# Packing the causal diagonal blocks of an attention layer into full 512-column tiles

## The edit

The diagonal of a chunk becomes a step of its own for the first block, one step that holds the second block (384 columns) and the fourth (128 columns) side by side, and a half of a step that two chunks share for their third blocks (256 columns each). A group has 34 steps, all of them 512 columns wide. One mask instruction of GpSimd covers both masked blocks of a tile. A chunk is projected in 8 units of full width (2 transposes, 2 of q, 2 of k, 2 of v with two row blocks each), the places of units, rotations, loads and stores are set anew, and the x of a later chunk is asked for at step 29 of the group two before it. The rotation of GpSimd waits for the low parts of the one before it. Ahead of the first step, VectorE normalises the first later chunk before it works out the score bound.

```diff
+class Part:
+    def __init__(self, c, kb, at, off, width):
+        self.c, self.kb = c, kb
+        self.columns, self.queries = slice(at, at + width), slice(off, off + width)
+        self.tokens = slice(c * CH + off, c * CH + off + width)
+        self.keys = slice(kb * P, (kb + 1) * P)
+
+class Step:
+    def __init__(self, g, *parts):
+        self.g, self.parts = g, parts
+        self.masked = [p.columns.start // P for p in parts if p.kb >= p.c * TT]
...
+    def full(c):
+        return [Step(g, Part(c, kb, 0, 0, CH)) for kb in range(c * TT)]
+
+    def first(c):
+        return Step(g, Part(c, c * TT, 0, 0, CH))
+
+    def second_and_fourth(c):
+        return Step(g, Part(c, c * TT + 1, 0, P, 3 * P), Part(c, c * TT + 3, 3 * P, 3 * P, P))
+
+    def third(*pair):
+        return Step(g, *(Part(c, c * TT + 2, 2 * P * i, 2 * P, 2 * P) for i, c in enumerate(pair)))
+
+    def alternate(diagonal, blocks):
+        for i, block in enumerate(blocks):
+            order.extend(diagonal[i:i + 1])
+            order.append(block)
...
+            alternate(ending, full(1))
+            alternate([first(1), second_and_fourth(1), third(1, 2)], full(2))
+            alternate([first(2), second_and_fourth(2)], full(3)[:2])
+            alternate([first(0), third(0, 3), second_and_fourth(0)], full(3)[2:])
+        ending = [first(3), second_and_fourth(3)]
...
-TURN, Q, K, V = 0, 2, 6, 10
-UNITS = 14
-FIRST_UNITS_AT = (5, 7, 9, 12, 14, 17, 23, 25, 27, 29, 31, 33, 35, 38)
-UNITS_AT = (2, 4, 6, 9, 11, 13, 18, 20, 22, 24, 29, 31, 33, 37)
-FIRST_Q_ROTATED_AT, Q_ROTATED_AT, K_ROTATED_AT = 20, 16, 36
+Q, K, V = 2, 4, 6
+UNITS = 8
+FIRST_UNITS_AT = (4, 6, 9, 10, 15, 18, 22, 29)
+UNITS_AT = (1, 4, 6, 9, 14, 17, 23, 29)
+Q_ROTATED_AT, K_ROTATED_AT = 12, 27
+STEPS = 34
...
@@ sync
-                if at == 5 and g + 1 < LATER:
-                    sp.wait_ge(f_xn_ready, g + 1)
-                    load_x(AHEAD + g + 1, x_sb[0], f_x_loaded)
-                if at == 11 and g >= 1:
+                if at == 5 and g >= 1:
                     store_chunk(NC * g - 1)
                     if g + 1 < GROUPS:
                         load_group(g + 1)
...
+                if at == 29 and g + 2 < LATER:
+                    load_later(g + 2)
@@ tensor, scores(m)
-                off = first_column(c, kb)
-                for side in range(SIDES):
-                    of = slice(side * ROWS, side * ROWS + R * HD)
-                    mm = pe.matmul(scores_slot(m)[:, side, off:CH], k_sb[g % 2][of, m % PAIRS, kb * P:(kb + 1) * P],
-                                   q_sb[g % 2][of, m % PAIRS, c * CH + off:(c + 1) * CH], start=True, stop=True)
+                for part in parts:
+                    for side in range(SIDES):
+                        of = slice(side * ROWS, side * ROWS + R * HD)
+                        mm = pe.matmul(scores_slot(m)[:, side, part.columns], k_sb[g % 2][of, pair, part.keys],
+                                       q_sb[g % 2][of, pair, part.tokens], start=True, stop=True)
@@ tensor, unit(i, kind)
-                    half_chunk, t = divmod((kind - Q) % TT, KD)
-                    mm = qk_column(to[:, 0:CH // 2], (kind - Q) // TT * KD + t, 0,
-                                   slice(half_chunk * CH // 2, (half_chunk + 1) * CH // 2))
+                    mm = qk_column(to[:, 0, :], kind - Q, 0)
                 else:
-                    mm = v_rows(to[:, 0:D], kind - V, 0)
+                    for t in range(2):
+                        mm = v_rows(to[:, 0, t * D:(t + 1) * D], 2 * (kind - V) + t, 0)
@@ scalar
-                off = first_column(c, kb)
-                nc.scalar.activation(probs[m % PB][:, :, off:CH], scores_slot(m)[:, :, off:CH], ACT.Exp,
-                                     scale=1.0 / HD).then_inc(probs_ready, 1)
+                nc.scalar.activation(probs[m % PB][:], scores_slot(m), ACT.Exp, scale=1.0 / HD).then_inc(probs_ready, 1)
@@ gpsimd
-                        nc.gpsimd.tensor_tensor(probs[m % PB][:, :, off:off + P], probs[m % PB][:, :, off:off + P],
-                                                tri_sb[:], ALU.mult).then_inc(probs_masked, 1)
+            def masks(n):
+                for m in (2 * n, 2 * n + 1):
+                    pool.wait_ge(probs_ready, m + 1)
+                    blocks = probs[m % PB][:].rearrange("p s (b q) -> p s b q", q=P)
+                    first, last = steps[n].masked[0], steps[n].masked[-1]
+                    of = blocks[:, :, first:last + 1:max(last - first, 1), :]
+                    nc.gpsimd.tensor_tensor(of, of, tri_sb[:].unsqueeze(2).to_broadcast([P, 2, len(steps[n].masked), P]),
+                                            ALU.mult).then_inc(probs_masked, 1)
```

More of the change, by code:

```diff
@@ L38 @@
 GROUPS = B * NG
-STEPS = TT * NC * (NC + 1) // 2
 KEPT = 83968
@@ L252, in root @@
         nc.gpsimd.tensor_tensor(self.cent_s[:], self.cent_n[:], self.cent_half[:], ALU.pow).then_inc(self.cent_rooted, 1)
-def step_order():
[L259 to L263, removed]
+class Part:
[4 more added lines that the diff above has]
+        self.keys = slice(kb * P, (kb + 1) * P)
@@ new lines @@
+class Step:
+    def __init__(self, g, *parts):
+        self.g, self.parts = g, parts
+        self.masked = [p.columns.start // P for p in parts if p.kb >= p.c * TT]
+def step_order():
+    order = []
+    def full(c):
[10 more added lines that the diff above has]
+            order.append(block)
+    ending = []
@@ L265, in step_order @@
     for g in range(GROUPS):
-        full = [[(g, c, kb) for kb in range(c * TT)] for c in range(NC)]
-        diagonal = [[(g, c, c * TT + t) for t in range(TT)] for c in range(NC)]
         if g == 0:
-            alternate(full[1], diagonal[0])
-        else:
[L271 to L279, removed]
@@ L280, in step_order @@
-        ending = diagonal[3]
+            order.append(full(1)[0])
+            alternate([first(0), second_and_fourth(0), third(0, 1)], full(1)[1:])
+            alternate([first(1), second_and_fourth(1)], full(2))
+            alternate([first(2), second_and_fourth(2), third(2, 3)], full(3))
+        else:
+            alternate(ending, full(1))
+            alternate([first(1), second_and_fourth(1), third(1, 2)], full(2))
+            alternate([first(2), second_and_fourth(2)], full(3)[:2])
+            alternate([first(0), third(0, 3), second_and_fourth(0)], full(3)[2:])
@@ L290 @@
+MISSING = 2
 LATER = NCH - AHEAD
-RING_PLACE = 1
 def unit_beside(n):
@@ L301, in place @@
 def place(n):
-    return (n + TT) // STEPS, (n + TT) % STEPS
+    return (n + MISSING) // STEPS, (n + MISSING) % STEPS
 def ring_order(steps):
@@ L313, in ring_order @@
             i, kind = unit_beside(n)
-            entries.insert(RING_PLACE, (False, i * UNITS + kind))
+            entries.insert(1, (False, i * UNITS + kind))
         ring.extend(entry for entry in entries if not entry[0] or entry[1] < 2 * len(steps))
@@ L438, in attend @@
     first_of, last_of = {}, {}
-    for n, (g, c, kb) in enumerate(steps):
-        first_of.setdefault((g, c), n)
-        last_of[g, c] = n
+    for n, step in enumerate(steps):
+        for part in step.parts:
+            first_of.setdefault((step.g, part.c), n)
+            last_of[step.g, part.c] = n
     finished = sorted(last_of, key=last_of.get)
-    finished_at = {last_of[x]: z for z, x in enumerate(finished)}
+    finished_at = {last_of[chunk]: z for z, chunk in enumerate(finished)}
     group_end = [max(last_of[g, c] for c in range(NC)) for g in range(GROUPS)]
-    on_diagonal = [kb >= c * TT for _, c, kb in steps]
     masks_by = [0]
-    for diagonal in on_diagonal:
-        masks_by.append(masks_by[-1] + 2 * diagonal)
+    for step in steps:
+        masks_by.append(masks_by[-1] + 2 * bool(step.masked))
     half, freed_by = {}, {}
     holder = [None, None]
[L452 to L457, removed]
+    for n, step in enumerate(steps):
+        for part in step.parts:
+            chunk = step.g, part.c
+            if first_of[chunk] == n:
+                k = [y is None or last_of[y] < n for y in holder].index(True)
+                half[chunk] = k
+                freed_by[chunk] = 0 if holder[k] is None else finished.index(holder[k]) + 1
+                holder[k] = chunk
     ring = ring_order(steps)
@@ L523, in _ @@
                 u = n % 2
-                if n + 2 == AHEAD:
-                    sp.wait_ge(xn_ready, done(n + 1))
+                for later in ((n + 3, n + 4) if n == 0 else (n + 4,)):
+                    if later < AHEAD:
+                        sp.wait_ge(xn_ready, done(later - 2))
+                        load_x(later, x_sb[later % 2], x_loaded[later % 2])
+                if n + 3 == AHEAD:
+                    sp.wait_ge(xn_ready, done(AHEAD - 1))
                     load_x(AHEAD, x_sb[0], f_x_loaded)
-                if n + 3 < AHEAD:
-                    sp.wait_ge(xn_ready, done(n + 1))
-                    load_x(n + 3, x_sb[1 - u], x_loaded[1 - u])
                 if n == 4:
```

(120 more changed lines are left out.)

8 lines of the change are left out of this document (1 added, 7 removed).

## What the kernel has to compute

```python
q = (x @ Wq.T).reshape(b, n, H, HD).transpose(0, 2, 1, 3)
k = (x @ Wk.T).reshape(b, n, H, HD).transpose(0, 2, 1, 3)
v = (x @ Wv.T).reshape(b, n, H, HD).transpose(0, 2, 1, 3)
q = _rope(q)
k = _rope(k)
add_mask = jnp.where(i[:, None] >= i[None, :], 0.0, NEG).astype(x.dtype)
scores = jnp.einsum('bhqd,bhkd->bhqk', q, k) * SCALE + add_mask
attn = jax.nn.softmax(scores, axis=-1)
out = jnp.einsum('bhqk,bhkd->bhqd', attn, v)
out = out.transpose(0, 2, 1, 3).reshape(b, n, H * HD)
return out @ Wo.T + bo
...
x = x + _L0_attn_ref(_layernorm(x, axis=-1), ...)
x = x + _L0_ffn_ref(_layernorm(x, axis=-1), ...)
```

## Where the time went without the edit

| what | value |
| --- | --- |
| median of three runs | 1763.01 us |
| the profiled execution | 1759.55 us, span 1757.8 us |
| TensorE busy (whole span) | 1658.9 us, 94% |
| ScalarE busy | 1349.7 us, 77% |
| GpSimd busy | 829.8 us, 47% |
| VectorE busy | 769.9 us, 44% |
| first exponential | at 85.95 us |
| last step's outputs | at 1240.48 us |

### One profiled run, no edit

How to read it: one execution, slowest core, us unless ns; L and a number is a source line. 1 busy time by engine, 2 the same in 40 slices (tenths; PEclk the granted TensorE clock), 3 DMA queues, 4 the chain that set the end, 5 groups by cost and what they waited for, 6 DMA issues and landing times. The chain is left out here.

```text
span 1757.8 us, 33275 instructions
## 1 busy us (share of the span) xinstructions
PE 1658.9 (94%) x12079; PEld 887.8 (51%) x12079; DVE 769.9 (44%) x1888; ACT 1349.7 (77%) x1748; POOL 829.8 (47%) x836
## 2 busy tenths in 40 slices
PE   6699999999999999999999999999499999999998
PEld 5533333334343333433333333333278888888887
DVE  6532232333324323333311212111268787878787
ACT  4477888888888888888889999999356565556553
POOL 3543444544445444445543333333355656565552
PEclk9889999999999999999999999999699999999999
DMA  5995736647274573735648536420301111121201
GB/s 177 264 207 155 126 85 112 119 125 127 80 128 100 109 125 115 130 87 106 112 121 137 87 62 106 64 50 10 102 1 60 49 49 58 38 69 36 72 12 37
DMA packets 82485, 167.27 MB, mean 95 GB/s; under 512 B 10572, under 2 KB 39412, under 8 KB 74676
## 3 DMA queue, kind: packets, MB, share of 16 engines
q1 hardware_dynamic: 82356, 165.57, 42.6%
HBM read 98.41 MB, written 67.11 MB: 94 GB/s over the span
## 5 line engine op out<-in xcount | busy, mean ns | idle before, releaser
L827 ACT ACTIVATE b_probs<-bank 128x1024 f32<-128x1024 f32 (+3 forms) x1280 | 1034.2, 933 | 118.4 <-PE bank L690 114.3
L893 POOL TENSOR_TENSOR b_probs<-b_probs,b_tri 128x256 f32<-128x256 f32 x512 | 369.3, 737 | 595.4 <-ACT b_probs L827 595.2
L710 PE MATMUL bank<-b_probs,b_v 128*32 128x512 f32 (+3 forms) x5120 | 602.9, 543 | 1.1 <-POOL b_probs L893 1.1
L690 PE MATMUL bank<-b_q,b_k 48*128 48x512 f32 (+3 forms) x2560 | 481.5, 435 | 32.1 <-ACT b_probs L827 15.4
L690 PEld LDWEIGHTS bank<-b_q,b_k 48*128 48x128 f32 x2560 | 214.9, 185 | 454.3 <-ACT b_probs L827 269.6
L1561 POOL TENSOR_TENSOR c_hid<-c_hid 128x512 fp32r<-128x512 f32 x128 | 165.5, 1294 | 195.2 <-ACT c_hid L1508 195.1
L1703 DVE SCALAR_TENSOR_TENSOR c_acc<-bank,c_gates,c_acc 128x256 f32<-128x256 f32 x448 | 191.9, 475 | 67.5 <-PE bank L1416 67.5
L1505 ACT ACTIVATE c_hid<-bank,c_b 128x512 f32<-128x512 f32 x128 | 88.3, 690 | 170.4 <-PE bank L1405 169.8
L1405 PE MATMUL bank<-c_xnT,c_w 128*128 128x512 f32 x768 | 203.9, 402 | 7.9 <-DVE c_xnT L1603 7.9
L1416 PE MATMUL bank<-c_w,c_hid 128*128 128x256 f32 x1536 | 209.0, 285 | 0.0
L1416 PEld LDWEIGHTS bank<-c_w,c_hid 128*128 128x128 f32 x1536 | 195.2, 188 | 10.1 <-issue 3.1
(11 more groups left out here) (131 smaller groups left out, 1176.1 us busy)
## 6 DMA issues: line engine op xcount, KB each, us to landing
parts_dram<-a_parts SPq DMA_DIRECT2D x64, 512.0 KB, 7.2
b_q<-parts_dram SPq DMA_DIRECT2D x90, 256.0 KB, 9.0
b_k<-parts_dram SPq DMA_DIRECT2D x90, 256.0 KB, 18.7
v_dram<-a_v SPq DMA_DIRECT2D x16, 1024.0 KB, 4.6
b_v<-v_dram SPq DMA_DIRECT2D x15, 1024.0 KB, 24.8
a_x<-x SPq DMA_DIRECT2D x16, 512.0 KB, 5.8
att_dram<-b_on SPq DMA_DIRECT2D x256, 32.0 KB, 1.8
c_att_sb<-att_dram SPq DMA_DIRECT2D x16, 512.0 KB, 4.5
```

Source lines behind the costliest of these rows:

```text
L690: mm = pe.matmul(scores_slot(m)[:, side, off:CH], k_sb[g % 2][of, m % PAIRS, kb * P:(kb + 1) * P], q_sb[g % 2][of, m % PAIRS, c * CH + off ...
L710: mm = pe.matmul(bank[2 * HD * j:2 * HD * (j + 1), 6 + half[g, c], off:CH], v_heads[g % 2][:, kb, j, :], probs[(2 * n + j // 2) % PB][:, j ...
L827: nc.scalar.activation(probs[m % PB][:, :, off:CH], scores_slot(m)[:, :, off:CH], ACT.Exp, scale=1.0 / HD).then_inc(probs_ready, 1)
L893: nc.gpsimd.tensor_tensor(probs[m % PB][:, :, off:off + P], probs[m % PB][:, :, off:off + P], tri_sb[:], ALU.mult).then_inc(probs_masked, 1)
```

## Forecast, written ahead of the run

The prediction took TensorE as the limit in eleven early groups and ScalarE in five late ones. From 1763 us it took 9 us late and 33 us early, giving 1721 us, range 1701 to 1744.

## On the chip

Faster: a run takes 4.6% less time than it did.

The changed kernel takes 1680.45 us (median of four runs, 1679.32 to 1682.61) against 1761.68 us before (four runs): a ratio of 0.9543, 95% interval 0.9523 to 0.9564. The profiled execution took 1679.83 us, span 1678.0 us.

What follows compares the result with a forecast made beforehand.

Steps and rivals of the forecast that it cites:

- TensorE limits the early groups: Early stage, later chunks being projected: TensorE busy 98.20 us of 100, ScalarE 87.39, exponentials waiting for scores.
- Early gain of 3 us per group: Eleven groups while later chunks are projected: wider projections, fewer slot visits and fewer wait rounds save 33 us in all.
- 1.3 us for wider q and k projections: Early groups, TensorE: 48 projections of 256 columns become 24 of 512, 7.8 us become 6.5 per group.
- estimate of 1.7 us: Early groups: six of fourteen visits to three score slots and six rounds of waits between scores and outputs go.
- Late gain of 1.8 us per group, 9 us: Five groups after the projections, ScalarE the limit: 12 fewer exponentials per group, about 0.15 us fixed part each.
- GpSimd's masks cost nothing: Masks of two blocks take up to twice 0.737 us, but outputs lag one step, so no loss was counted.
- the other side: Masked pairs delay outputs 1.0 us at six steps of sixteen groups: 96 us exposed, 1817 us; slower chance 0.04.
- 0.89 for faster: Whole kernel: chance of being faster by over 0.5%, beside 0.07 for within 0.5% and 0.04 for slower.

## Afterwards

### Why the prediction was wrong in size and right in direction

The cause of the outcome is TensorE's time per group in the early stage, while later chunks are projected (eleven groups; the five behind them are the late stage). Before, an early group took 75.06 us; with the exponentials cut to half their columns, so that ScalarE no longer mattered, it still took 71.71, with TensorE busy 493.94 of 500 us. The change brought these to 69.73 and 67.47. Eleven such groups at 5.33 us are 58.7 of the 79.8 us by which the span fell. The prediction had 42 us in all and stopped at 1721 us; the kernel took 1680.45, below the range of 1701 to 1744.

- **TensorE limits the early groups.** Right. It is the reading of 98.20 of 100 us busy beside ScalarE's 87.39, and the halved exponentials confirm it: 71.71 of 75.06 us remain.
- **Early gain of 3 us per group.** This is the term that failed, 33 us for 58.7. It had 1.3 us for wider q and k projections and an estimate of 1.7 us for six fewer visits of projection units to the ring of slots and six fewer steps. The first is right by busy times, as it was worked out (7.8 to 6.6 us), and 0.9 us by the distances between starts. With halved exponentials, the late groups, which have no units, fell by 2.03 us: that is packing. The rest of the early fall, 2.21 us, is the units: 0.9 for q and k, 0.4 for v, and 0.9 in which TensorE no longer waits for VectorE to read the units of transposes. Another 1.1 us came from the wait between ScalarE and TensorE above that floor (3.35 us before, 2.26 after). So the estimate of 1.7 us stood for about 4.4.

  What was not read from the trace is the fixed cost of a batch. A batch is the matmuls that TensorE runs for scores before it turns to outputs, or for outputs before it turns to scores. A step's outputs cost 0.15 us plus 0.21 per 128 columns, so a 128-column batch takes 0.36 us, and scores of 128 columns take 0.37 where 512 take 0.66. Six steps fewer at about 0.35 us each were in the timeline to be counted. The Trainium skill says in "TensorE: Matmul & The Clock Gate", section "Step-by-step: what each phase is for", that the drain of one matmul overlaps the fill of the next. The trace agrees within a packed batch: 384 and 128 columns together take the 1.00 us of one 512-column batch. The 0.15 us comes once for each turn between scores and outputs; what in the turn takes it, no run shows.
- **The preamble.** The sum had no term for it, and this failed too. The diff also moved the loads of x ahead of the stores at the start. Before, VectorE waited 6.03 us for that load and TensorE 4.51, and the granted clock at 40 to 70 us was 0.89. With the loads moved alone that clock was 1.00, as it is after the change, and the kernel before took 1748.00 us instead of 1759.61, and in the changed kernel the first exponential's table load stands at 75.22 us instead of 84.66, 9.4 us of the gain.
- **Late gain of 1.8 us per group, 9 us.** Near in size, 63.85 to 62.39 or 7.3 us over five groups, but in part by luck. The prediction took 0.15 us as the fixed part of an exponential, from busy times, and had twelve of them go. By the distances between starts at 950 to 1150 us, exponentials of 1,024 columns follow each other every 0.907 us before and those of 768 columns every 0.691: 0.216 us per 256 columns, which leaves 0.04 us fixed, or 0.5 us for twelve. The rest went elsewhere. The eight of 256 columns in a group came every 0.427 us, 0.17 us more than that slope gives them, 1.3 us per group that the change removed; what they waited for, no run shows. Part of it was given back: after the change those of 1,024 columns come every 0.917 us. The Trainium skill, "ScalarE: Activation LUTs", section "What ACT_TABLE_LOAD costs", has 186 ns plus 0.833 ns per column for an instruction with immediate scale and bias, of which 93 ns overlap with its neighbour: as an estimate from that page, 93 ns per instruction, or 1.1 us per group. The trace has less: 0.907 us is 0.05 us above that page's slope for 1,024 columns, and the measurement decides.
- **GpSimd's masks cost nothing.** Nearly right, as far as the trace shows. The chance of the other side rested on 1 us more of waiting at six steps per group, because a mask of two blocks might take twice as long as one of a single block; it took 1.285 us against 0.737. At 300 to 800 us the profile after shows TensorE's weight loads waiting for masks for 10.4 us, at most 1.5 us per group, beside the 46.5 us that ScalarE waits for scores:

```profile
ACT b_probs L859 <- PE bank L725: 46.5, 51, 1.3
...
PEld bank L747 <- POOL b_probs L930: 10.4, 22, 0.6
```

- **The chances.** 0.89 for faster fits what came; the range was built around a sum with one missing part and one mis-sized one, and both made the forecast too slow.

The two parts of the change did not add up at first. Eight full-width units alone on the old steps gave 0.69 us per early group (1752.86 us), and 14 half units put back on the packed steps lost 2.74, without one group that a dip of the clock slowed (1715.21 us). Moving seven of the same eight units by one step in the old order gave 2.40 us per group (1735.40 us). So the gap was one of places, worth 1.7 us per group. In the slower of these two runs, the scores right behind a unit are those of a tile narrower than 512 columns for five units of eight; in the faster one for none. That makes narrow tiles behind units the likely reason, and the packed kernel has no narrow tiles at all. No run moved them alone, so it is not shown.

### What to carry to other kernels

When TensorE is the limit and its work comes in small batches of two kinds, count batches as well as columns: read start-to-start distances at several widths from the timeline, split them into a fixed part and a slope, and multiply the fixed part by the batches that go. Shrinking the other engine's work in one run, whose results are then wrong and whose time alone counts, shows how much of a period is TensorE's own. Read costs as distances between starts where work overlaps, as busy time counts the tail of each run. And cost every hunk of a diff, loads moved in a preamble too: here that hunk alone took 11.6 us off the kernel before.

### What the runs showed of the hardware that was not expected

- A step's output matmuls (four heads, 32 columns of the array each, eight records in the trace) cost 0.15 us on top of 0.21 us per 128 columns (0.36, 0.57, 0.79, 0.99 us for 128, 256, 384, 512), and parts of different widths in one batch share the fixed part.
- The projections of v, 256 columns each, take 0.904 us from start to the next batch in runs of six and 1.624 us in runs of twelve, with the same shapes: a fixed part of about 0.2 us comes once per run.
- TensorE stood idle 4.51 us in the preamble of the kernel before, and the twelve projections behind that took 5.35 us where twelve had taken 3.00: the granted clock was 0.50 at 56 to 60 us, the lower level of 1.2 GHz.
- Of eight projection units, seven moved by one step each, with the same instructions in all, changed an early group from 74.38 to 72.66 us.
